# Second attention of a two-layer gated block: turned position sums, pairwise position value products, keys and dummies moved

**Trace summary.** How to read it: one execution, slowest core, us unless ns; L and a number is a source line. 1 busy time by engine, 2 the same in 40 slices (tenths; PEclk the granted TensorE clock), 3 DMA queues, 4 the chain that set the end, 5 groups by cost and what they waited for, 6 DMA issues and landing times. The chain is left out here.

```text
span 335.1 us, 4769 instructions; the slowest of 8 cores (329.7 to 335.1 us)
## 1 busy us (share of the span) xinstructions
PE 247.7 (74%) x1530; PEld 192.6 (57%) x1530; DVE 227.4 (68%) x551; ACT 177.2 (53%) x393; POOL 111.9 (33%) x152
## 2 busy tenths in 40 slices
PE   0889967499999995005765275797879468999996
PEld 0889864388888874004221042552479447888875
DVE  5899878855778686984799978720930163776673
ACT  3067860247778988423997282460440115874750
POOL 8782040400737644506763100876000000011311
PEclk9999999769999999557899559558975565988999
DMA  5999821100000000003497452197301400320001
GB/s 140 282 181 157 249 73 46 52 3 0 2 0 1 2 1 0 0 0 71 94 272 176 43 77 35 33 221 171 80 2 21 44 1 0 138 119 0 2 0 31
DMA packets 53908, 23.61 MB, mean 70 GB/s; under 512 B 41300, under 2 KB 49340, under 8 KB 53580
## 3 DMA queue, kind: packets, MB, share of 16 engines
q1 hardware_dynamic: 53596, 23.32, 31.7%
q10 hardware_dynamic: 288, 0.00, 0.0%
HBM read 20.09 MB, written 3.23 MB: 70 GB/s over the span
## 5 line engine op out<-in xcount | busy, mean ns | idle before, releaser
L613 PEld LDWEIGHTS banks<-values,c_t 128*128 128x128 f32 x256 | 35.2, 201 | 6.5 <-DVE c_t L419 1.8
L597 PE MATMUL banks<-q_masked,k_pad 128*128 128x256 f32 x128 | 38.0, 426 | 0.0
L1559 POOL TENSOR_TENSOR KT<-KT,stage_xt 128x512 f32<-128x512 f32 x6 | 7.7, 1290 | 89.9 <-DVE stage_xt L1588 89.9
L613 PE MATMUL banks<-values,c_t 128*128 128x68 f32 x256 | 34.0, 277 | 1.1 <-DVE c_t L419 1.0
L419 DVE TENSOR_TENSOR c_t<-banks,decay 128x512 f32<-128x512 f32 x32 | 22.1, 691 | 14.8 <-PE banks L613 8.8
L1637 ACT ACTIVATE W_raw<-banks,b_cols 128x512 f32<-128x512 f32 x32 | 21.1, 684 | 11.8 <-PE banks L1659 11.3
L597 PEld LDWEIGHTS banks<-q_masked,k_pad 128*128 128x128 f32 x128 | 24.6, 212 | 2.8 <-issue 0.3
L690 ACT ACTIVATE decay<-banks 128x512 f32<-128x512 f32 x32 | 19.0, 596 | 13.0 <-PE banks L604 12.8
L254 POOL TENSOR_TENSOR values<-C,value_mean 64x1024 f32<-64x1024 f32 x8 | 15.5, 1937 | 28.0 <-DVE value_mean L324 27.4
L568 PE MATMUL banks<-gate_w,C 128*128 128x16 f32 x64 | 14.3, 372 | 10.0 <-DMA C<-in_ctx_t_dram 10.0
L700 ACT ACTIVATE hsq<-banks 64x128 f32<-64x128 f32 x64 | 17.3, 270 | 7.2 <-PE banks L613 6.6
(11 more groups left out here) (336 smaller groups left out, 662.4 us busy)
## 6 DMA issues: line engine op xcount, KB each, us to landing
X<-in_x_dram SPq DMA_DIRECT2D x4, 512.0 KB, 8.5
C<-in_ctx_t_dram SPq DMA_DIRECT2D x4, 512.0 KB, 9.5
k_pad<-in_ctx_t_dram SPq DMA_DIRECT2D x4, 512.0 KB, 10.6
C<-in_ctx_v_dram SPq DMA_DIRECT2D x4, 512.0 KB, 5.7
W_raw<-in_W_dram SPq DMA_DIRECT2D x1, 2048.0 KB, 13.2
rel_dram<-C SPq DMA_DIRECT2D x8, 256.0 KB, 3.9
W_raw<-rel_dram SPq DMA_DIRECT2D x8, 256.0 KB, 6.0
C<-weight_dram SPq DMA_DIRECT2D x2, 1024.0 KB, 7.3
```

Of the source, the lines that this page charges most:

```text
L597: ins = pe.matmul(banks[n % SCORE_BANKS].rearrange("p (k c s) -> p k c s", k=MASKS, c=2)[:, :, c, :], m.k_pad[:, 2 * n + c].rearrange("p r ...
L613: ins = pe.matmul(banks[6 + n % 2][:, 4 * W * k:4 * W * (k + 1)], m.c_t[n % 2][:, P * k:P * (k + 1)], tile[:, k], start=True, stop=True)
```

**Old kernel.**

- time before, median of 3 runs: 336.56 us (336.19 to 336.95)
- the profiled execution's own time: 336.81 us
- its span on the slowest core (core 5): 335.1 us
- spans of the 8 cores: 329.7 to 335.1 us
- mean granted TensorE clock, core 5: 0.834
- TensorE matmul busy: 247.7 us (74%)
- VectorE busy: 227.4 us (68%)
- ScalarE busy: 177.2 us (53%)
- GpSimd busy: 111.9 us (33%)

**Computes.**

```python
q = proj(query, Wq, bq); k = proj(key, Wk, bk); v = proj(value, Wv, bv)   # b h t d
A = jnp.einsum('bhtd,bhsd->bhts', q, k)
Brel = jnp.einsum('bhtd,tsd->bhts', q, pos_k)
scores = (A + Brel) / math.sqrt(DK)
neg = jnp.finfo(scores.dtype).min
m = mask[:, None, :, :] == 0
scores = jnp.where(m, neg, scores)
attn = jax.nn.softmax(scores, axis=-1)
attn = jnp.where(m, 0.0, attn)
x = jnp.einsum('bhts,bhsd->bhtd', attn, v)
x = x + jnp.einsum('bhts,tsd->bhtd', attn, pos_v)
x = x.transpose(0, 2, 1, 3).reshape(b, -1, F)
return x @ Wo.T + bo
...
x = x + jnp.tanh(g_xattn[1]) * _L1_xattn_ref(_layernorm(x, axis=-1), ctx_1024, ctx_1024, ...)
x = x + jnp.tanh(g_ffn[1]) * _L1_ffn_ref(_layernorm(x, axis=-1), ...)
```

**Patch.**

- Position sums: the operands change places, so that the table is the stationary one and the queries stream; the sums come out with keys on the partitions. They are copied into one tile (rel_t) and added to the scores by eight fp32 products for each tile, which turn them. The trip to HBM and back is gone.
- The scores of the first two tiles come ahead of the position sums; PSUM banks are dealt anew.
- Position value products: for each pair of tiles separately, 64 products of 32 columns on four strips of the array; the first pair's stand between and behind the transposes of the last tiles. Their save to HBM writes rows of 1 KB; the second pair's is issued by ScalarE. Read back per pair.
- The masked copies of the keys (inner keys) are made by ScalarE, four operations, two of them in the stage before.
- The clamp of the row maximum is gone; instead the reciprocal sum is set to 0 where a row has no visible key, once for each pair.
- Dummy products stand in four gaps of the query's projection and spreading; those before the second scores are gone.

```diff
@@ -839,2 +839,8 @@
 
+def inner_keys(act, m, r):
+
+    out = m.X[:, OWN:5 * OWN, :].rearrange("p (n r) f -> p n r f", r=4)[:, :, r]
+    return act.activation(out, m.KT[:, :].rearrange("p (n f) -> p n f", f=P), ACT.Copy, scale=m.inner_mask[:, r:r + 1])
+
+
 def low_parts(eng, raw, high, low):
...
@@ -1079,2 +1085,5 @@
         high_parts(act, m, range(4))
+        act.wait_ge(m.lw.k_out, 1)
+        for r in range(2):
+            inner_keys(act, m, r)
 
...
@@ -1127,11 +1136,11 @@
     PAIRS, HT = 2, GROUP // 2
-    EARLY, WARM = 4, 4
+    EARLY = 4
     bias_q = m.proj_bias[:, 0:1]
     spread_bank = [m.ps[k] for k in (4, 5, 6, 7, 2, 3, 0, 1)]
-    rel_bank = spread_bank[0:4]
-    scores = [m.banks[:, 1024 * j:1024 * (j + 1)] for j in range(GROUP)]
+    rel_bank = m.ps[0:4]
+    scores = [m.banks[:, 1024 * k:1024 * (k + 1)] for k in (2, 3, 0, 1)]
     turned = scores
-    value_bank = (m.ps[0], m.ps[2], m.ps[4], m.ps[6])
-    pos_sums = (m.ps[1], m.ps[3])
-    att_bank = (m.ps[5], m.ps[7])
+    value_bank = (m.ps[4], m.ps[6], m.ps[0], m.ps[2])
+    pos_sums = (m.ps[5], m.ps[1])
+    att_bank = (m.ps[3], m.ps[7])
     own = slice(0, OWN)
...
@@ -1142,4 +1151,12 @@
 
-    def rel_tile(n):
-        return m.rel[n // 4][:, 512 * (n % 4):512 * (n % 4 + 1)]
+    def saved_sums(u, g):
+
+        return m.pv_dram[32 * u:32 * (u + 1), cols(g, 16)].rearrange("n t e -> n (t e)")
+
+    def rel_tokens(n):
+
+        return m.rel_t[:, :, :, cols(n, 8)]
+
+    def rel_sums(n):
+        return rel_bank[n % 4].rearrange("p (t y c) -> p y c t", y=GROUP * NH1 // 2, c=2)
 
...
@@ -1152,23 +1169,11 @@
 
-        for n in range(8):
-            sp.wait_ge(rl.out[n % 4], n // 4 + 1)
-            sp.dma_start(m.rel_dram[8 * n:8 * (n + 1)].rearrange("t y s -> y t s"), rel_tile(n).rearrange("y (t s) -> y t s", s=S)).then_inc(rl.saved, 16)
-
-        sp.wait_ge(rl.saved, 8 * 16)
-        for j in range(GROUP):
-            sp.wait_ge(sm.w1_low, j + 1)
-            for c in range(2):
-                rows = m.rel_dram.rearrange("t (x b n) s -> t b x (n s)", x=2, n=8)[:, 2 * j + c]
-                sp.dma_start(m.rel_in[j][c * S:(c + 1) * S].rearrange("p (x n) s -> p x (n s)", x=2), rows).then_inc(m.rel_sem[j], 16)
-
-        for part in range(2):
-            tokens = slice(32 * part, 32 * (part + 1))
-            sp.wait_ge(sm.pv_out, part + 1)
-            for p in range(2):
-                saved = m.pv_dram[:, 32 * part + p:32 * (part + 1):2]
-                sp.dma_start(saved, m.pv[p * S:(p + 1) * S, 256 * part:256 * (part + 1)].rearrange("n (t e) -> n t e", e=2 * DH1)).then_inc(sm.pv_saved, 16)
-            sp.wait_ge(sm.pv_saved, 32 * (part + 1))
+        for u in range(PAIRS):
+            rows = slice(32 * u, 32 * (u + 1))
+            if u == 0:
+                sp.wait_ge(sm.pv_out, 1)
+                for g in range(4):
+                    sp.dma_start(saved_sums(0, g), m.pv[group(g), cols(0, 256)]).then_inc(sm.pv_saved[0], 16)
+            sp.wait_ge(sm.pv_saved[u], 64)
             for c in range(2):
-                rows = slice(c * S + 32 * part, c * S + 32 * (part + 1))
-                sp.dma_start(m.pv_in[rows, :, :], m.pv_dram.rearrange("(n c) t e -> c t n e", c=2)[c, tokens]).then_inc(sm.pv_back, 16)
+                sp.dma_start(m.pv_in[c * S:(c + 1) * S, cols(u, 16), :], m.pv_dram[rows].rearrange("(n c) t e -> c t n e", c=2)[c]).then_inc(sm.pv_back[u], 16)
 
...
@@ -1184,9 +1189,2 @@
 
-        dve.wait_ge(m.lw.k_out, 1)
-        inner = m.inner_mask[:, :].unsqueeze(2).to_broadcast([P, 4, P])
-        for n in range(OWN):
-            k = m.KT[:, cols(n, P)].unsqueeze(1).to_broadcast([P, 4, P])
-            ins = dve.tensor_tensor(m.k_inner[n][:, :, :], k, inner, ALU.mult)
-        ins.then_inc(pj.keys, 1)
-
         for r in range(OWN // 2):
...
@@ -1210,3 +1208,3 @@
                 dve.wait_ge(pj.spread, 4 * u + r + 1)
-                dve.tensor_copy(m.q_left[:, :, 2 * r + u, :], spread_bank[4 * u + r].rearrange("p (b t) -> p b t", t=S)).then_inc(pj.spread_out[r], 1)
+                dve.tensor_copy(m.q_left[:, :, 2 * r + u, :], spread_bank[4 * u + r].rearrange("p (j x) -> p j x", j=GROUP)).then_inc(pj.spread_out[r], 1)
         dve.wait_ge(m.mask_in_sem, 16)
...
@@ -1216,3 +1214,3 @@
             dve.wait_ge(rl.done, n + 1)
-            dve.tensor_copy(rel_tile(n), rel_bank[n % 4]).then_inc(rl.out[n % 4], 1)
+            dve.tensor_copy(rel_tokens(n), rel_sums(n)).then_inc(rl.out[n % 4], 1)
 
...
@@ -1220,8 +1218,6 @@
 
-            top = m.row_max[:, j % 2, :]
+            top = m.row_max[:, j, :]
             dve.wait_ge(sm.added, j + 1)
             dve.tensor_reduce(top, heads(j), AX, ALU.max).then_inc(sm.maxed, 1)
-            dve.wait_ge(sm.maxed, 2 * j + 1)
-            dve.tensor_scalar(top, top, FAR / 10, None, ALU.max).then_inc(sm.maxed, 1)
-            dve.wait_ge(sm.maxed, 2 * j + 2)
+            dve.wait_ge(sm.maxed, j + 1)
             dve.tensor_tensor(m.soft[j][:, :, :], heads(j), top.unsqueeze(2).to_broadcast([P, NH1, S]), ALU.subtract).then_inc(sm.shifted, 1)
...
@@ -1237,3 +1233,6 @@
             step.link(dve.reciprocal(total, total))
-            dve.wait_ge(sm.pv_back, 64)
+
+            seen = m.row_max[:, tiles, :].rearrange("p i h -> p (i h)")
+            step.link(dve.scalar_tensor_tensor(total, seen, FAR / 10, total, ALU.is_ge, ALU.mult))
+            dve.wait_ge(sm.pv_back[u], 32)
             att = m.att[:, tiles, :].rearrange("p i (h d) -> p (i h) d", d=DH1)
...
@@ -1280,2 +1279,5 @@
         act.activation(rstd, rstd, ACT.Exp, scale=-0.5).then_inc(st.root, 1)
+        for r in (2, 3):
+            ins = inner_keys(act, m, r)
+        ins.then_inc(pj.keys, 1)
         act.wait_ge(pj.turned, 1)
...
@@ -1313,5 +1315,5 @@
 
-        def pos_out(part):
-            act.wait_ge(sm.pv_done, part + 1)
-            act.copy(m.pv[:, cols(part, 256)], pos_sums[part][:, 0:256]).then_inc(sm.pv_out, 1)
+        def pos_out(u):
+            act.wait_ge(sm.pv_done, u + 1)
+            act.copy(m.pv[:, cols(u, 256)], pos_sums[u][:, 0:256]).then_inc(sm.pv_out, 1)
 
...
@@ -1332,2 +1334,5 @@
         pos_out(1)
+        act.wait_ge(sm.pv_out, 2)
+        for g in range(4):
+            act.dma_start(saved_sums(1, g), m.pv[group(g), cols(1, 256)]).then_inc(sm.pv_saved[1], 16)
         for j in range(1, GROUP):
...
@@ -1338,8 +1343,8 @@
     def tensor(pe):
-        def stay_warm(count):
+        def stay_warm(count, bank):
             wide = m.choose[:, :, :, :].rearrange("p u t x -> p (u t x)")[:, 0:512]
             for _ in range(count):
-                pe.matmul(rel_bank[3], m.ident_bf[:, :], wide, start=True, stop=True)
+                pe.matmul(bank, m.ident_bf[:, :], wide, start=True, stop=True)
 
-        stay_warm(EARLY)
+        stay_warm(EARLY, m.ps[7])
         pe.wait_ge(pj.normed, 1)
...
@@ -1348,4 +1353,6 @@
         ins.then_inc(pj.turned, 1)
+        stay_warm(2, m.ps[7])
         pe.wait_ge(pj.xt_out, 1)
         pe.matmul(m.ps[1], m.proj_t[:, 0, :], m.stage_xt[:, :], start=True, stop=True).then_inc(pj.q_done, 1)
+        stay_warm(3, m.ps[0])
 
...
@@ -1362,16 +1369,19 @@
                         ins.then_inc(pj.spread, 1)
+                if u == 0 and part < 2:
+                    stay_warm(3 - part, m.ps[0])
 
-        q = m.q_left[:, :, :, :].rearrange("k b n t -> k (b n) t")
-        pe.wait_ge(m.lw.moved, 16 + 32 * len(RIGHT_PARTS))
-        for r in range(4):
-            pe.wait_ge(pj.spread_out[r], 2)
-        for n in range(8):
-            reach(pe, rl.out[n % 4], n // 4)
-            for k in range(8):
-                t = 8 * n + k
-                for x in range(2):
-                    rows = slice(S * x, S * x + STACK)
-                    ins = pe.matmul(rel_bank[n % 4][S * x:S * (x + 1), k * S:(k + 1) * S], q[rows, :, t],
-                                    m.pos_right[rows, t % 16, (t // 16) * S:(t // 16 + 1) * S], start=True, stop=True)
-            ins.then_inc(rl.done, 1)
+        def relative():
+            q = m.q_left[:, :, :, :].rearrange("k j n (c t) -> k (j n c) t", c=2)
+            pe.wait_ge(m.lw.moved, 16 + 32 * len(RIGHT_PARTS))
+            for r in range(4):
+                pe.wait_ge(pj.spread_out[r], 2)
+            for n in range(8):
+                reach(pe, rl.out[n % 4], n // 4)
+                for k in range(8):
+                    t = 8 * n + k
+                    for x in range(2):
+                        rows = slice(S * x, S * x + STACK)
+                        ins = pe.matmul(rel_bank[n % 4][S * x:S * (x + 1), k * S:(k + 1) * S],
+                                        m.pos_right[rows, t % 16, (t // 16) * S:(t // 16 + 1) * S], q[rows, :, t], start=True, stop=True)
+                ins.then_inc(rl.done, 1)
 
...
@@ -1386,2 +1396,4 @@
                                   m.k_inner[j][group(r), :, c * S:(c + 1) * S], start=phase == 0, stop=False).then_inc(sm.strips, 1)
+
+        def mask_keys(u):
```

(86 more changed lines are left out.)

**After the run.** Faster: a run takes 4.3% less time than it did.

The kernel takes 321.65 us (median of 4 runs, 321.12 to 322.88) against 336.38 us (334.92 to 336.95): a ratio of 0.957, 95% interval 0.9533 to 0.9606, or 14.7 us less. The profiled execution's slowest core is core 5 again, with a span of 319.4 us against 335.1.

What follows compares the result with a forecast made beforehand. One chain from normalizing x to the router, with two HBM detours, sets the time. Terms -2 (first detour), -0.8, -2.7, -1.9 and -1.3 sum to -8.7, about -9.5 with dummies: 327.0 us, range 321.5 to 332.5.

Steps and rivals of the forecast that it cites:

- net of shorter waits: Chain from normalizing x to the router: shortened and added waits together give -8.7 us, about -9.5 with dummies.
- a cost was put at 5 us: TensorE before the last tile is turned: four shifts, later scores, additions and half the value products queue, costing 5 us.
- a saving at 2.7 us: Position value products behind the last tile: 9.27 becomes about 4.2 us (-5), less 2.3 for the first pair's second half.
- the save's term: Save of position value sums: 1 KB rows instead of 64-byte pieces, 3.87 becomes about 2 us (-1.9).
- 13.6 of trip away: Position sums' detour through HBM, from their end at 221.36 to the last addition's start at 234.92: 13.6 us removed.
- 1.2 for the scores ahead: First scores ahead of the position sums: +1.2 us after using an idle gap; two phases of 1.16 us plus a drain.
- 1.9 for masks: Masks put in place of the first detour on the chain: 1.9 us.
- 3.4 for an addition at half clock: First addition, no longer hidden: 1.98 us at nearly full clock, taken as 3.4 us as small products hold 0.5.
- 0.8 for the keys' products moved to ScalarE: Key products moved: -0.8 us on the chain.
- some 65 ns: Pace behind the forecast that the second pair's 64 value products behind the last tile take about 4.2 us.
- Weighing of the first pair off the end: First pair's weighing leaves the end of the chain: -1.3 us.
- round the sum up by 0.8 us: Dummies keeping the clock up for part of the stretch: the sum goes from -8.7 to about -9.5 us.

**Why the prediction was right in its direction and too small in its sum.**

The forecast was 327.0 us, faster by 9.4; the kernel took 321.65 us, faster by 14.7, at the lower edge of the stated range. That it lay inside the range, by 0.15 us, is luck. The net of shorter waits was the right kind of mechanism; but a cost was put at 5 us that measured 0.3, a saving at 2.7 us that measured 6.6, and the save's term had the wrong sign. The terms below are those of the slowest core, core 5, whose span fell from 335.1 to 319.4 us; where core 5 is unlike the others, the median of the cores stands beside it.

**The main cause of the outcome.** There are two halves. One is the position value products: with them in their old form and place again (all of them behind the last tile, on two halves of the array, old save and read back, and the first tile's ordinary value products behind the last tile too) the changed kernel took 329.0 us, so they are worth 7.3 us (5 to 11 us, an estimate from the intervals of the two ratios). The other, 7.5 us (4.2 to 8.9 by its interval), is mainly that the first addition no longer waits: neither for the trip of the position sums through HBM nor for the queue on TensorE (scores, masks and dummies) that this trip had hidden. Of these the trip is the smaller part. In the kernel before, the first addition waited only 0.46 us for the transfer once that queue was done (0.5 to 2.0 us over the cores). The kernel before with nothing but that trip removed took 334.4 us, 1.9 us less (0.6 to 2.6 by its interval), because two rounds of scores, two of masks and the dummies still filled the 10 us ahead of the first addition. Only with the first scores ahead of the sums, the second behind two additions and the dummies away did the rest come, about 5.6 us, with some 0.9 us in it from the keys' products on ScalarE (VectorE turned to the queries 4.38 us after it began to normalize x instead of 5.24). How the 5.6 us divide among the three moves was not tried. From the end of the sums to the first maximum it was 12.4 us before, 11.7 us with the trip removed alone and 5.3 us after the whole change, each on its slowest core (medians 12.3, 11.0 and 4.1 us).

**From x to the first maximum** the prediction added up to -7.9 us (13.6 of trip away, 1.2 for the scores ahead, 1.9 for masks, 3.4 for an addition at half clock, 0.8 for the keys' products moved to ScalarE). Measured: 30.27 us became 22.48, -7.8 (medians 30.2 and 21.3). The addition took 3.45 us at a granted clock of 0.5, as forecast. The rest of the agreement is luck, as two errors cancel. The 13.6 us ran to 234.92 us, called the start of the last addition; that is the second of four, the first started at 231.71 and the first maximum at 233.73, 12.4 us after the sums, so 1.2 us too much was credited. And from x to the start of the sums it was to grow by 0.4 us (1.2 less 0.8), but went from 10.6 to 10.0 us; without the dummies in the gaps it was 11.0 us, as forecast.

**From there to the last turned tile** it took +5 us, for four shifts with scores, additions and value products between them on TensorE. That step failed: 13.92 us became 14.22. The forecast gave no working for the 5 us; it held that small products keep the clock at 0.5. In fact the clock rose from 0.5 to 1.0 while the first two additions streamed (0.50 in 220.1 to 223.6 us, 0.76 in the next 3.6 us, 1.0 from 227), and then an addition took 1.8 us, a tile's transposes 0.88 us, and half a pair's position value products 1.04 us. VectorE, with 2.4 us for each tile, set most of the pace again; it waited 1.9 us for TensorE in between. At the median the stretch grew by 1.4 us, to 14.2. The forecast for both stretches together, from x to the last turned tile, was -2.9 us, and they measured -7.5 us (median -7.6): most of what the sum lacked is here and in the next term.

**Position value products behind the last turned tile**: forecast -2.7 us, measured 11.13 to 4.50 us, -6.6 (median 10.3 to 4.3 us). Of this 1.83 us are the first tile's ordinary value products, which moved ahead of the last tile and had no term in the forecast; they took 1.83 us at half clock on core 5, and 1.04 us in their new place. The position value products alone went from 9.3 to 4.5 us, -4.8. The forecast gave a product of 32 columns some 65 ns; it takes 33. Two experiments show why. In the kernel before, dummies that held the clock at 1.0 into these products left them at 9.4 us, the same as at half clock. In the changed kernel, the same narrow products issued one strip after the other took 98 ns each at clock 1.0 and 100 ns at 0.5, and the kernel 327.2 us. So the clock is not the cause, and narrow weights alone would lose: 98 ns in place of 145, for twice as many products. The order that changes the strip at every product brings the factor of three. The Trainium skill, page TensorEngine Tiling (Array Packing), section Tiling Modes, says that different tiles of the array can load weights and multiply in parallel; this order experiment agrees, 98 against 33 ns. The order also changes which tokens neighbouring products read, and that was not tried by itself. A hole of 1.28 us without a wait in the trace (0.8 to 1.3 us on all eight cores; none with the strips taken one after the other) ate part of the gain; what makes it was not tried.

**Save and read back**: forecast -1.9 us, since rows of 1 KB replace pieces of 64 bytes; measured +1.9, from 8.46 to 10.33 us. Core 5 is the extreme; the median went from 8.5 to 9.2 us, +0.7. The sign was wrong either way. From the end of the copy to the landing of the save the median was 4.6 us before and is 4.5 us after. ScalarE issued the four transfers for 2.2 to 2.7 us while SyncE issued the first pair's read back. With one transfer in place of the four it landed after 3.9 us. With the four transfers kept, but the narrow products one strip after the other, which puts the first pair's read back 3.6 us ahead of them, the issues took 1.8 us and the save landed after 3.0 us. What the forecast missed is that the first pair's read back and the second pair's save now start at the same moment; in the kernel before the second save came 1.3 us behind the first read back. The number of issues is the smaller part. What rows of 1 KB in place of 64 bytes save by themselves was not tried. The read back itself went from 3.10 to 3.96 us (median 3.1 to 3.7); it was 3.1 us in the median with one issue, but also with four issues and without the dummies in the gaps, so what slowed it stays open.

**Weighing of the first pair off the end**: forecast -1.3, measured -1.4 (2.34 to 0.94 us). **Before x** the two profiled runs differ by 0.6 us, and **after the weighing** by 1.5 us (65.5 to 64.0). In the kernel before, the granted clock dips to 0.81 and 0.93 in the middle of the experts; in the kernel after it stays at 1.0 there. The medians of the cores differ by 0.6 us only, so little hangs on it.

**The dummies in the gaps** were to round the sum up by 0.8 us; without them the changed kernel took 321.0 us, no slower, though the cores' median from x to the first maximum was 23.1 us instead of 21.3. They kept the first scores at 0.69 us a phase instead of 1.16, but the position sums, which take 7.2 us of that stretch, do not follow the clock.

**What to carry to other kernels.**

When a transfer ends the wait, list what the other engines do under it: that work stays when the transfer goes, and the gain is the difference, unless the work moves too (here 1.9 us alone and 7.5 us with the queue reordered and the keys' products moved). For small products that load new weights each time, try an order that changes the strip at every product (here 33 ns against 98), and measure their pace rather than derive it from the clock. Before a save is shortened, look at what else will be under way when it is issued: here a read back at the same moment cost more than four issues in place of one.

**What the runs showed of the hardware.**

- Position sums (bf16, 48 rows, 64 columns of weights, 64 columns streamed) keep their pace at either clock: 128 in 7.14 us, with as many entries (24) touching the microsecond from 214 us, at a granted clock of 1.0, as the one from 216 us, at 0.5. Streaming the strided operand instead of loading it as weights changed nothing (7.27 us before).
- The fp32 position value products keep theirs as well: 145 ns (64 columns, alternate halves; 18 entries touch each microsecond at 1.0 and at 0.5) and 98 to 100 ns (32 columns, one strip) at 1.0 and at 0.5. The ordinary value products of the same kernels, whose weights are not strided, do follow it: 16 of them in 1.04 us at 1.0 and in 1.83 us at 0.5. That the stride is the reason was not tried.
- The clock fell from 1.0 to 0.5 under an unbroken row of such small products, in the middle of the position sums (at about 215 us) and of the value products (255 us in the kernel before with dummies). TensorE's last gap lay some 3 and 9 us back, 0.28 and 0.47 us long.
- Four transfers of 32 KB, issued by ScalarE in a row, took 2.2 to 2.7 us to issue on the 8 cores while SyncE issued a read back at the same moment, and 1.8 us when it had done so 3.6 us earlier. The last landed 4.5 us after the copy in the first case and 3.0 us after it in the second (medians).
